# Reordering VectorE's turn in the second edge convolution of a graph network kernel

**Profile.** How to read it: one execution, slowest core, us unless ns; L and a number is a source line. 1 busy time by engine, 2 the same in 40 slices (tenths; PEclk the granted TensorE clock), 3 DMA queues, 4 the chain that set the end, 5 groups by cost and what they waited for, 6 DMA issues and landing times.

```text
span 3962.8 us, 106771 instructions
## 1 busy us (share of the span) xinstructions
PE 3423.9 (86%) x29290; PEld 2892.1 (73%) x29291; DVE 3293.1 (83%) x6445; ACT 2902.1 (73%) x3881; POOL 2815.6 (71%) x2743
## 2 busy tenths in 40 slices
PE   3569999999999699999999996888886888878887
PEld 3448888888888477777777776788885777757776
DVE  6789999999999688888888887888876788768886
ACT  2159999999999599999999984555432567646675
POOL 5557777777777477777777766787754777657774
PEclk9999999999999899999999997887777999989998
DMA  6011111111111321111111111111111222212221
GB/s 82 28 19 24 24 24 24 24 26 24 24 24 24 22 31 29 31 29 31 29 31 29 31 28 28 33 32 32 29 22 27 44 43 43 39 35 44 43 43 30
DMA packets 284087, 125.42 MB, mean 32 GB/s; under 512 B 178942, under 2 KB 258770, under 8 KB 284054
## 3 DMA queue, kind: packets, MB, share of 16 engines
q1 hardware_dynamic: 186838, 89.52, 9.8%
q0 software_dynamic: 83104, 29.07, 7.9%
q10 hardware_dynamic: 14112, 6.43, 0.7%
HBM read 123.01 MB, written 1.78 MB: 31 GB/s over the span
## 4 chain that ended last, share of the span: by engine, by line
PE 33%; POOL 24%; issue 22%; DVE 10%; DMA 4%; DVEq 3%; ACT 3%; ACTq 1%; POOLq 0%; SPq 0%
POOL gb L486 17%; PE ps L813 10%; PE ps L797 10%; POOL gb L476 6%; PE ps L920 4%; PE ps L868 2%; PE ps L803 2%; PE ps L711 2%; DMA eat<-vtab 2%; DMA gb<-table,idx 2%; PE ps L936 1%; ACT rest L676 1%; DVE rest L1074 1%; DVE xt L1185 1%; ACT rest L682 1%
## 5 line engine op out<-in xcount | busy, mean ns | idle before, releaser
L486 POOL DMA_INDIRECT gb<-table,idx x1568 | 1612.5, 1028 | 554.2 <-issue 449.6
L476 POOL DMA_INDIRECT gb<-table,idx x1029 | 1088.4, 1058 | 484.6 <-issue 437.7
L797 PE MATMUL ps<-big,oh 128*128 128x286 f32 (+1 forms) x7840 | 1257.1, 307 | 1.8 <-DVE big L1225 1.8
L797 PEld LDWEIGHTS ps<-big,oh 128*128 128x128 f32 x7840 | 1065.1, 191 | 125.0 <-DVE big L1225 2.3
L813 PE MATMUL ps<-w,ht 128*128 128x320 f32 x3136 | 1009.1, 445 | 108.5 <-DVE xt L1185 106.4
L587 ACT ACTIVATE oh<-iota_f,src_n 128x640 fp32r<-128x640 f32 x1372 | 1024.7, 815 | 0.0
L590 ACT ACTIVATE oh<-oh,ones 128x2560 fp32r<-128x2560 f32 (+1 forms) x392 | 849.3, 2167 | 12.8
L813 PEld LDWEIGHTS ps<-w,ht 128*128 128x128 f32 x3136 | 556.7, 191 | 372.5 <-DVE xt L1185 186.8
L1185 DVE TENSOR_TENSOR xt<-ps,gb 128x640 f32<-128x640 f32 x784 | 643.4, 821 | 80.2 <-PE ps L813 26.6
L1193 DVE TENSOR_REDUCE msg<-xt 128x80 f32<-128x1280 f32 (+1 forms) x392 | 580.9, 1482 | 0.0
L920 PE MATMUL ps<-tabb,oht 128*128 128x240 bf16 x4410 | 516.5, 277 | 46.3 <-DVE mk L1469 28.9
(11 more groups left out here) (228 smaller groups left out, 2898.4 us busy)
## 6 DMA issues: line engine op xcount, KB each, us to landing
gb<-table,idx POOLq DMA_INDIRECT x2597, 2.4
eat<-in_eat SPq DMA_DIRECT2D x196, 192.0 KB, 2.4
eat<-vtab SPq DMA_DIRECT2D x98, 160.0 KB
eat<-vtab SPq DMA_DIRECT2D x49, 288.0 KB
eat<-vtab SPq DMA_DIRECT2D x98, 128.0 KB
rest<-in_edge_attr ACTq DMA_DIRECT2D x98, 64.0 KB, 1.8
idx<-in_src SPq DMA_DIRECT2D x245, 4.0 KB
idx<-in_dst SPq DMA_DIRECT2D x196, 4.0 KB
```

The source lines that it names most:

```text
L476: nc.gpsimd.indirect_dma_start(out=(gb if p == 2 else gr)[:, b, t, 0:tabw[p]], out_offset=None, in_=tabs[p], in_offset=bass.IndirectOffset ...
L486: nc.gpsimd.indirect_dma_start(out=gb[:, b, t, 0:tabw[p]], out_offset=None, in_=tabs[p], in_offset=bass.IndirectOffsetOnAxis(ap=idx[:, b, ...
L797: mm = nc.tensor.matmul(out, oh5[:, b, t, c * P:(c + 1) * P], big[:, b, t, 0:W], start=False, stop=False, skip_group_check=True)
```

**Starting point.**

- median of 3 runs: 3963.18 us
- profiled execution, own time: 3964.63 us
- its span in the profile: 3962.8 us
- VectorE busy in the span: 3293.1 us (83%)
- TensorE matmul busy: 3423.9 us (86%)
- ScalarE busy: 2902.1 us (73%)
- GpSimd busy: 2815.6 us (71%)
- gathers of both edge convolutions (L486): 1612.5 us in 1568 instructions
- mean granted TensorE clock: 0.943

**Computes.**

```python
w = _edge_weights(edge_attr, fc1_w1, fc1_b1, fc1_w2, fc1_b2)   # relu(e @ w1 + b1) @ w2 + b2
wa = w[:, :NS * NS].reshape(E, NS, NS)
wb = w[:, NS * NS:].reshape(E, NV, NS)
s = s0[dst]
v = v0[dst]
path_a = jnp.einsum('ei,eij->ej', s, wa)
path_b = jnp.einsum('eic,ec,eij->ej', v, sh1, wb) * float(1.0 / np.sqrt(3.0))
msg = (path_a + path_b) * float(1.0 / np.sqrt(NS + NV))
node1 = _seg_mean(msg, src, N)
return _bn_scalar(node1, bn1_gs, bn1_bs)
```

**Patch.** Only the second convolution changes (`l == 1`). In its turns the cast of the second half of turn s - 1 comes behind the first spread instead of ahead of it. The compare that makes the eighth one-hot tile moves from the middle of the turn to behind the last product and the cast. The turn's last two operations change places: the subtraction of the first half, then the sum of the second half. The operations, their shapes and the waits that each of them makes are the same.

```diff
+                def last_onehot(s, b, first):
+                    if not first:
+                        dve.wait_ge(sc_mm[l], s * T)
+                    V.tensor_scalar(oh5[:, b, AT, :], iota_f[:, 0:CW], src_v[:, bass.ds(s, 1), AT], None,
+                                    ALU.is_equal).then_inc(l_done[l], 1)
...
                     products_of(s, b, 0, first)
-                    if prior:
+                    if prior and l == 0:
                         split_half(s - 1, 1 - b, 1, first)
                         spread_half(s - 1, 1 - b, 0, first)
+                    elif prior:
+                        spread_half(s - 1, 1 - b, 0, first)
+                        split_half(s - 1, 1 - b, 1, first)
                     products_of(s, b, 1, first)
                     if prior:
                         low_half(s - 1, 1 - b, 1)
...
                     V.tensor_tensor(oh_h[:, b, :, :], bc(one_sup(src_h, s), NH), repeat(iota_f[:, 0:NH], 1, T),
                                     ALU.is_equal).then_inc(l_done[l], 1)
-                    if not first:
-                        dve.wait_ge(sc_mm[l], s * T)
-                    V.tensor_scalar(oh5[:, b, AT, :], iota_f[:, 0:CW], src_v[:, bass.ds(s, 1), AT], None,
-                                    ALU.is_equal).then_inc(l_done[l], 1)
+                    if l == 0:
+                        last_onehot(s, b, first)
                     reduce_half(s, b, 0, first)
...
                     products_of(s, b, 3, first)
                     split_half(s, b, 0, first)
-                    reduce_half(s, b, 1, first)
-                    low_half(s, b, 0)
                     if l == 0:
+                        reduce_half(s, b, 1, first)
+                        low_half(s, b, 0)
                         vectors(s, b, 1)
+                    else:
+                        last_onehot(s, b, first)
+                        low_half(s, b, 0)
+                        reduce_half(s, b, 1, first)
```

**Outcome.** The edit saved 0.94% of the run time.

The change made the kernel faster: 3926.37 us median of 3 runs (3923.96 to 3932.37) against 3963.18 us, 36.8 us less; ratio 0.9906, 95% interval 0.9887 to 0.9926. The profiled execution took 3923.96 us, with a span of 3922.2 us.

The account below looks back on a forecast made before the run. The prediction took GpSimd's gathers to set the second convolution's pace, with ScalarE next. A turn falling from 10.45 to about 10.18 us over 92 turns saves 25 us, giving 3938 us, range 3922 to 3956 us.

Parts of the forecast that it names:

- GpSimd sets the pace: Second convolution: GpSimd's eight gathers a turn, 0.30 us apart, wait for no buffer and set the turn's 10.45 us.
- Held gathers as the price: Second convolution: gathers starting inside VectorE's two-input products or compares are held until those end, about 0.46 us a turn.
- The moved compare frees the spread: Taking the 0.55 us compare from mid-turn starts the second spread about 0.46 us earlier, freeing most of 0.46 us.
- The long sum at the end of the turn: Second convolution: the long sum, now last in a turn, falls where VectorE idled; no separate size given.
- The floor of a turn: Second convolution: ScalarE comes next, so a turn can't fall much below 10.1 us; about 10.18 us expected.
- ScalarE's room: ScalarE's idle time for the hidden layer: 9.3 us in some 34 turns, 0.27 us a turn.

**Why the prediction was right, and where its sum fell short.**

**The cause.** The kernel gained 36.8 us (3963.18 to 3926.37 us) because the gathers that GpSimd issues in the second convolution almost never start inside VectorE's second spread or its compare any more, where they were held. The stage lost 38.4 us (1017.3 to 978.9 us), and the mean of its 736 gathers fell from 1001 to 948 ns with the same median of 944 ns and the same gaps, 39 us in all. What shows it is a kernel with the old order in which only the first input of that spread came from PSUM instead of SBUF (the numbers it scatters are then not the network's): a gather that started 0.33 us into the spread took 0.95 us instead of 1.30 us, and the kernel took 3925.25 us, as fast as with the change.

**GpSimd sets the pace: right.** The prediction held that a turn before the change is as long as GpSimd's eight gathers with their gaps. Over 1600 to 2200 us of that kernel 99.2% of the chain of waits are gathers and gaps, and taking the stretch out of the gathers through the PSUM input, with the order and the waits as they were, took a turn from 10.38 to 10.01 us.

**Held gathers as the price: right, under too wide a rule.** The prediction put 0.46 us a turn down to gathers that start inside a two-input product or the compare and are held until it ends. Summed over the 736 gathers of before, the time above the median of 944 ns is 42.0 us (736.8 us less 736 times 0.944), which is 0.46 us a turn. Of it 35.2 us are in gathers that start inside a spread and 6.8 us in those that start inside the compare; after the change 2.7 us are left. But not every two-input product holds a gather: before the change 166 gathers began inside VectorE's products of edge weights and gathered rows, which take one input from PSUM, and none of them took over 0.95 us. The Trainium skill, page "SBUF — State Buffer", section "Who interferes with whom", says that a VectorE instruction with two SBUF inputs contends with a GpSimd instruction that reads SBUF, and that one with at most one SBUF input outside the two-port modes does not. For the spread the traces agree: a gather that began about 0.33 us into it took 0.36 us more with two SBUF inputs, and no more than 0.01 us with one.

**The moved compare frees the spread: right, but by another alignment than argued.** With the compare alone moved, the kernel took 3933.42 us and its stage 978.0 us. With everything but the compare moved it took 3965.91 us against 3963.89 us, and the gather that began inside the second spread took 1.30 us as before. The prediction had the second spread nearly over when a turn's seventh gather begins, and the compare ending about where the eighth begins. After the change VectorE waits for no gather to land, and both lie later among the gathers: the spread (1908.79 to 1909.60 us) is between the starts of the seventh and the eighth gather (1908.55 and 1909.80 us), and the compare (from 1901.34 us) is between those of the next turn's first and second (1901.05 and 1902.31 us). That they are clear of the starts at this place as well was not worked out beforehand, and in that part the outcome was luck.

**The long sum at the end of the turn: worth nothing.** The prediction noted that it would fall where VectorE idled. It does, but that idle time was not on the path: with the compare moved and the sum and the cast left where they were the stage took 978.0 us, with all three moved 978.9 us.

**The floor of a turn was put too high.** The prediction expected 25 us from this stage, by a turn that falls from 10.45 to 10.18 us on average; measured over the gathers and their gaps it fell to 10.02 us, 39.3 us over 92 turns. The term that was sized wrong is ScalarE's room. The prediction gave ScalarE 0.27 us of idle time a turn, took 10.1 us as the least a turn could come to, and stopped another 0.08 us above that, a margin for which it named no row. In the trace a late turn fell to 10.00 us, 0.38 us less, and the stretch that stayed is 0.03 us a turn (2.7 us in 92 turns). Two rows of ScalarE's timeline, before and then after, show why its room was larger than the idle time shown:

```profile
1917.12 2.44 ACT L590 ACTIVATE oh<-oh,ones 128x2560 fp32r<-128x2560 f32 x1
...
1919.81 0.69 ACT L580 ACTIVATE ht<-ps,b 113x512 f32<-113x512 f32 x1 [0.26 <-PE ps L803]
```

```profile
1908.56 2.43 ACT L590 ACTIVATE oh<-oh,ones 128x2560 fp32r<-128x2560 f32 x1
...
1910.90 0.67 ACT L580 ACTIVATE ht<-ps,b 113x512 f32<-113x512 f32 x1
```

From start to start it was 2.69 us with the wait and 2.34 us without it: 0.35 us, not the 0.26 us in the bracket, because successive ScalarE instructions overlap by about 0.1 us in the rows when none waits (2.43 us of duration against 2.34 us between starts). The instruction after these two also starts 0.02 us sooner, and the two together make 0.37 us of the 0.38.

**What stays open.** Eight unheld gathers with their gaps come to 9.99 us and ScalarE's turn to 10.00 us. The chain names ScalarE, and VectorE waits for no gather, but no run took work from either engine to see which of the two would end the turn next. Nor did a run show why the compare holds a gather too: its shape and inputs were never changed.

**What to carry to other kernels.**

When GpSimd issues gathers without a pause, compare their median with their mean: a gap between the two is time in which they were held, and the timeline shows which VectorE instruction was running when each long one began. An operation with two SBUF inputs, or a compare such as the one here, can cost a gather most of the time that the operation still has to run (0.36 us where 0.49 us of the spread were left), even though VectorE itself has slack; move it off the starts, or take one input from PSUM. To size what the next engine allows, add its starts from one instruction to the next, not busy time and idle brackets.

**What the runs showed of the hardware.**

In these traces a spread held a gather only if it was running when the gather began: after the change the second spread begins 0.24 us into the gather of 1908.55 us, and both keep their usual time (0.81 and 0.94 us). The Trainium skill, page "SBUF — State Buffer", section "🔬 SBUF: two separate sides", describes the shared pair as held for the whole instruction, with the other side blocked; here neither was, and the measurement decides.

An operation that had only just begun did not hold one either. In the kernel before, the first product of a late turn has 96 columns and both inputs in SBUF; it began at 1914.74 us and took 0.32 us, and the gather that began 0.03 us into it took its usual time:

```profile
1914.77 0.94 POOL L486 DMA_INDIRECT gb<-table,idx  x1 [0.30 <-issue]
```

Of the 34 gathers that began in that product, all within 0.05 us of its start, 32 took 0.94 to 0.95 us, and the product took 0.29 to 0.33 us; the two that began last took 1.03 us, and the product 0.26 us. So either of the two could be the one that waits.

The compare differs from the spread. After the change it begins 0.26 to 0.60 us into a gather in nearly every turn, and these gathers hold 1.6 us of the 2.7 us that stayed: where it began 0.28 us in, the gather took 0.94 us, at 0.31 us 0.98 us, and at 0.46 us 1.12 us.

VectorE can be held as well, by a gather that is already running. With the second spread's first input in PSUM, the timeline near 1911 us shows a gather and then VectorE's cast:

```profile
1911.20 0.94 POOL L486 DMA_INDIRECT gb<-table,idx  x1 [0.30 <-issue]
1911.82 0.35 DVE L1211 CAST parts<-msg 128x64 fp32r<-128x64 f32 x1
```

The cast took 0.35 us instead of its usual 0.18 us and ended at 1912.17 us, with the gather (1912.14 us). The casts of that kernel that began 0.61 to 0.62 us into a gather took 0.34 to 0.35 us. In the kernel before, casts that began 0.1 to 0.43 us into one took 0.18 to 0.19 us. After the change, casts that began 0.78 us into one, too late to end before it, took 0.18 to 0.19 us. What in the gather holds the cast was not tried.
